# Selecting the experts' tokens per batch half, one half inside attention and one inside the first two expert units

**Profile.** How to read it: one execution, slowest core, us unless ns; L and a number is a source line. 1 busy time by engine, 2 the same in 40 slices (tenths; PEclk the granted TensorE clock), 3 DMA queues, 4 the chain that set the end, 5 groups by cost and what they waited for, 6 DMA issues and landing times.

```text
span 1184.0 us, 19243 instructions
## 1 busy us (share of the span) xinstructions
PE 991.5 (84%) x6998; PEld 825.8 (70%) x6998; DVE 661.5 (56%) x1502; ACT 590.6 (50%) x1105; POOL 732.2 (62%) x658
## 2 busy tenths in 40 slices
PE   0515686988889898887459999999999999999996
PEld 0203355767777777665338888888988888888885
DVE  6768546677777777663635534534544444453441
ACT  0112222777787777786424544544454454454442
POOL 2464233788888878888233765756666665665654
PEclk9967788999999999896669999999999999999999
DMA  8112677797798788711313554454554555554433
GB/s 212 71 71 72 124 138 170 125 131 146 138 140 140 132 151 139 122 36 40 115 54 89 103 107 112 86 108 112 111 103 111 101 95 111 117 99 107 81 54 36
DMA packets 105951, 127.62 MB, mean 108 GB/s; under 512 B 12288, under 2 KB 92160, under 8 KB 104832
## 3 DMA queue, kind: packets, MB, share of 16 engines
q1 hardware_dynamic: 81280, 92.81, 36.5%
q0 software_dynamic: 24576, 33.57, 17.3%
HBM read 79.67 MB, written 46.14 MB: 106 GB/s over the span
## 4 chain that ended last, share of the span: by engine, by line
PE 48%; DVE 2%; POOL 1%; issue 1%; DMA 0%; ACT 0%; POOLq 0%; ACTq 0%
PE y_ps L1170 15%; PE gate_ps L1156 15%; PE value_ps L1156 15%; PE xT_ps L1137 2%; DVE top_index L1310 1%; DVE top L1304 1%; DVE work L1312 0%; PE gate_ps L1179 0%; POOL out L1112 0%; POOL x_rows L1101 0%; DMA x_rows<-normed_scratch,slot_row 0%; DMA rw2s<-in_L_ffn_router_w 0%; ACT xg_hi L1203 0%; DVE L L1302 0%; DVE rw_shifted L1294 0%
## 5 line engine op out<-in xcount | busy, mean ns | idle before, releaser
L1112 POOL DMA_INDIRECT out<-y_rows,slot_row x128 | 202.9, 1585 | 192.3 <-ACT y_rows L1216 163.1
L250 POOL TENSOR_TENSOR probs_k<-probs_full,probs_k 128x512 f16<-128x512 f32 x192 | 223.2, 1170 | 66.1 <-ACT probs_k L652 65.8
L1279 DVE TENSOR_TENSOR hidden<-silu_g,value_ps 128x512 f32<-128x512 f32 x128 | 88.0, 688 | 306.3 <-PE value_ps L1156 171.5
L1224 ACT ACTIVATE silu_g<-gate_ps 128x512 f32<-128x512 f32 x128 | 76.6, 598 | 276.6 <-PE gate_ps L1156 276.6
L1101 POOL DMA_INDIRECT x_rows<-normed_scratch,slot_row x128 | 146.9, 1148 | 56.2 <-issue 38.7
L645 ACT ACTIVATE probs_full<-scoresT_ps,log 128x512 f32<-128x512 f32 x192 | 131.8, 686 | 88.0 <-PE scoresT_ps L476 57.9
L1170 PE MATMUL y_ps<-w_hi,hidden_lo 128*128 128x256 f32 x512 | 144.9, 283 | 0.0
L1170 PE MATMUL y_ps<-w_lo,hidden_hi 128*128 128x256 f32 x512 | 144.9, 283 | 0.0
L1170 PE MATMUL y_ps<-w_hi,hidden_hi 128*128 128x256 f32 x512 | 144.7, 283 | 0.0
L652 ACT ACTIVATE probs_k<-probs_full 128x512 f16<-128x512 f32 x192 | 119.7, 624 | 0.0
L1156 PE MATMUL gate_ps<-xg_hi,w_hi 128*128 128x512 f32 x256 | 103.4, 404 | 2.1 <-ACT xg_hi L1203 2.1
(11 more groups left out here) (206 smaller groups left out, 2335.8 us busy)
## 6 DMA issues: line engine op xcount, KB each, us to landing
w_raw<-in_L_ffn_w SPq DMA_DIRECT2D x48, 512.0 KB, 4.1
q_stack<-q_scratch SPq DMA_DIRECT2D x96, 128.0 KB, 4.9
k_stack<-k_scratch SPq DMA_DIRECT2D x96, 128.0 KB, 8.1
x_tile<-in_x SPq DMA_DIRECT2D x4, 1024.0 KB, 5.2
h_scratch<-rec_tile SPq DMA_DIRECT2D x4, 1024.0 KB, 3.9
hacc<-h_scratch SPq DMA_DIRECT2D x4, 1024.0 KB, 5.4
q_scratch<-q_hi SPq DMA_DIRECT2D x16, 256.0 KB, 2.2
q_scratch<-q_lo SPq DMA_DIRECT2D x16, 256.0 KB, 2.6
```

Of the source, the lines that this page charges most:

```text
L250: G.tensor_tensor(probs(b, 1, n), pf[N % 3][:].rearrange("p (a q) -> p a q", a=4 if n % 3 == 2 else 2), probs(b, 0, n), ALU.subtract).then ...
L1112: G.indirect_dma_start(out=rows, out_offset=bass.IndirectOffsetOnAxis(ap=idx[:, col:col + 1], axis=0), in_=ys[c][:, j, :], in_offset=None, ...
L1224: A.activation(sg[ft % 2][:], GP[ft % 2][:], ACT.Silu).then_inc(silu_done, 1)
L1279: V.tensor_tensor(hf[ft % 2][:], sg[ft % 2][:], VP[ft % 2][:], ALU.mult).then_inc(hf_done, 1)
```

**Timings so far.**

| | us |
|---|---|
| median of three runs | 1186.17 (1183.14 to 1188.56) |
| the profiled execution | 1185.83 |
| its span, first to last instruction | 1184.00 |
| PE busy in the span | 991.5 (84%) |
| DVE busy | 661.5 (56%) |
| ACT busy | 590.6 (50%) |
| POOL busy | 732.2 (62%) |
| mean granted clock of TensorE | 0.938 of full speed |

**Computes.**

```python
router_logits = silu(hidden_states @ router_w1) @ router_w2
expert_probs = softmax(router_logits.transpose(0, 2, 1), axis=-1)
expert_weights, token_indices = top_k(expert_probs, cap)          # cap = 64 of 256 rows
expert_weights = expert_weights / (expert_weights.sum(-1, keepdims=True) + 1e-09)
expert_inputs = h[token_indices]                                   # per image and expert
out = ((silu(x @ w1) * (x @ w2)) @ w3) * expert_weights            # per expert
output = zeros.at[token_indices].add(out)                          # per image
```

**Modification.**

1. The selection's tiles move out of `experts` into an object `sel`, made by `selection_tiles`. Their memory is that of ring place 0 of the q stacks, which becomes a tile of `mid`; `experts` keeps the room free. `wraw` gets room of its own.
2. `front` selects for images 0 to 7 (row tile r = 0) within its steps: ACT's Silu of four 512-column pieces at step 150; SP's load of `rw2s` at 181, behind the last score product of image 12; POOL's memset and row bases at 182 and the eight shifted copies at 183 to 190; PE's eight logits, two a step, at 192 to 195 into a bank of the scores; DVE's copy at 196 and one round a step at 196 to 203, the index list at 204; at 205 PE's transpose and ACT's two Exps, both behind a wait for the list; at 206 DVE's row numbers and weights; at 208 PE's transpose of the weights, at 209 DVE's copy of them.
3. The slots are laid out anew: a row tile's list is written twice across the columns, so that its transpose puts two images of the same batch half into a slot tile. Half c of a unit is now batch half c.
4. `experts` begins with the gathers of units 0 and 1. The order of units is (e, c) = (0,0), (1,0), (0,1), (1,1), then as before.
5. Images 8 to 15 are selected in `experts`: Silu and logits at its start, three rounds (HEAD) before the low part of unit 0's rows, four rounds between the products of unit 0, the last behind it; the lists, row numbers and weights in unit 1. The turn of unit 2 stands behind unit 1's fourth quarter.
6. Expert 0's weights have their low parts from DVE, expert 1's from POOL behind the first two gathers; expert 1's weights are split at the end of unit 0, expert 2's at the end of unit 3.

```diff
+        with ExitStack() as early:
+            sel = selection_tiles(lambda n, s, d=F32: early.enter_context(nc.sbuf_tensor(n, s, d)), S, E, CAP)
         with ExitStack() as mid:
...
+            QS0 = sbm("q_stack0", [P, J, 2, S], F32R)
...
+def top_round(c, V, sel, r, k, last):
+    src = (sel.wk if k else sel.L)[r]
+    new = sel.top[:, r, 8 * k:8 * k + 8]
+    c.wait()
+    c.step(V.max(new, src[:]))
+    c.wait()
+    if k == 0:
+        c.step(V.tensor_scalar(sel.nm[:, r:r + 1], sel.top[:, r, 0:1], -1.0, None, ALU.mult))
+    c.step(V.max_index(sel.ix[:, r, 8 * k:8 * k + 8], new, src[:]))
+    if not last:
+        c.step(V.match_replace(sel.wk[r][:], new, src[:], BIG))
...
+def slot_rows(V, sel, r, pos, done):
+    for i in range(2):
+        h = slice(64 * i, 64 * i + 64)
+        V.tensor_tensor(sel.idx[h, r], pos[h].rearrange("p (j i e) -> p j i e", j=4, i=2)[:, :, i], sel.base[h, r], ALU.add).then_inc(done, 1)
...
+def top_weights(c, V, sel, r, done):
+    c.step(V.reciprocal(sel.Z[:, r:r + 1], sel.Z[:, r:r + 1]))
+    c.wait()
+    c.step(V.tensor_scalar(sel.et[:, r], sel.et[:, r], sel.Z[:, r:r + 1], None, ALU.mult))
+    c.wait()
+    c.step(V.tensor_reduce(sel.tot[:, r:r + 1], sel.et[:, r:r + 1], AX.X, ALU.add))
...
+    V.tensor_scalar(sel.wt[:, r], sel.et[:, r:r + 1].broadcast_to([P, 2, sel.et.shape[2]]), sel.tot[:, r:r + 1], None, ALU.mult).then_inc(done, 1)
...
+        SILU, LOAD, SHIFT, LOGITS, TOP = 150, 181, 182, 192, 196
+        ROUNDS = CAP // 8
...
+                    if t == SHIFT:
+                        g.wait_ge(st_ps, NB * 13)
+                        G.memset(sel.rw2p[:], 0.0).then_inc(rw2_done, 1)
+                        for i in range(2):
+                            G.iota(sel.base[64 * i:64 * i + 64], pattern=[[8 * S, 2], [2 * S, 4], [0, E]], base=i * S, channel_multiplier=0,
+                                   allow_small_or_imprecise_dtypes=True).then_inc(base_done, 1)
...
+                    if 0 < t - SHIFT <= 8:
+                        i = t - SHIFT - 1
+                        G.tensor_copy(sel.rw2p[:, i, i * E:(i + 1) * E], sel.rw2s[:]).then_inc(rw2_done, 1)
+                        g.wait_ge(rw2_done, 2 + i)
...
+                    if t == LOAD:
+                        sp.wait_ge(st_ps, NB * 13)
+                        sp.dma_start(sel.rw2s[:], rw2).then_inc(rw2_in, 16)
...
+                    if 0 <= t - LOGITS < 4:
+                        n = t - LOGITS
+                        pe.wait_ge(hid_done, n + 1)
+                        if n == 0:
+                            pe.wait_ge(rw2_done, 9)
+                            pe.wait_ge(s_max, NB * B)
+                        for b in (2 * n, 2 * n + 1):
+                            ins = pe.matmul(SR[0][:, 0:S], sel.rw2p[:, b], rh[:, b * S:(b + 1) * S], start=(b == 0), stop=(b == 7))
...
+                    if t == TOP + ROUNDS + 1:
+                        pe.wait_ge(lists_done, 1)
+                        pe.transpose(SR[1][:, 0:P], sel.ixf[:, 0].rearrange("p i s -> p (i s)"), ident[:]).then_inc(pos_ps, 1)
+                    if t == TOP + ROUNDS + 4:
+                        pe.wait_ge(w_done, 1)
+                        pe.wait_ge(idx_done, 2)
+                        pe.transpose(SR[1][:, P:2 * P], sel.wt[:, 0].rearrange("p i s -> p (i s)"), ident[:]).then_inc(w_ps, 1)
...
+                    if t == SILU:
+                        act.wait_ge(rh_done, 8)
+                        for n in range(4):
+                            A.activation(rh[:, 512 * n:512 * (n + 1)], rh[:, 512 * n:512 * (n + 1)], ACT.Silu).then_inc(hid_done, 1)
+                    if t == TOP + ROUNDS + 1:
+                        act.wait_ge(lists_done, 1)
+                        A.activation(sel.ex[:], sel.L[0][:], ACT.Exp, bias=sel.nm[:, 0:1], accum_out=sel.Z[:, 0:1]).then_inc(ex_done, 1)
+                        A.activation(sel.et[:, 0], sel.top[:, 0], ACT.Exp, bias=sel.nm[:, 0:1]).then_inc(et_done, 1)
...
+                    if t == TOP:
+                        v.wait_ge(lg_ps, 1)
+                        tp.step(V.tensor_copy(sel.L[0][:], SR[0][:, 0:S]))
+                    if 0 <= t - TOP < ROUNDS:
+                        top_round(tp, V, sel, 0, t - TOP, t - TOP == ROUNDS - 1)
+                    if t == TOP + ROUNDS:
+                        tp.wait()
+                        V.tensor_copy(sel.ixf[:, 0], sel.ix[:, 0:1].broadcast_to([P, 2, CAP])).then_inc(lists_done, 1)
+                    if t == TOP + ROUNDS + 2:
+                        v.wait_ge(pos_ps, 1)
+                        v.wait_ge(base_done, 2)
+                        slot_rows(V, sel, 0, SR[1][:, 0:P], idx_done)
+                        v.wait_ge(ex_done, 1)
+                        v.wait_ge(et_done, 1)
+                        top_weights(tp, V, sel, 0, w_done)
...
+    SEQ = [(0, 0), (1, 0), (0, 1), (1, 1)] + [(e, c) for e in range(2, E) for c in range(2)]
+    HEAD = 3
...
+        sb("selection_room", [P, 4096])
...
             def gather(U):
+                e, c = SEQ[U]
+                if U >= 2:
                     g.wait_ge(xt_ps, U - 1)
+                if U == 2:
+                    g.wait_ge(idx_done, 2)
...
-            g.wait_ge(idx_done, 1)
             gather(0)
             gather(1)
+            for m in range(3):
+                g.wait_ge(whi, 3 + m + 1)
+                G.tensor_tensor(W[1][m][1][:], raw[m][:], W[1][m][0][:].bitcast(F32), ALU.subtract).then_inc(w1_lo, 1)
...
+                    if U == 1 and ft == 0:
+                        pe.wait_ge(lists_done, 1)
+                        pe.transpose(XP[0][:, 0:P], sel.ixf[:, 1].rearrange("p i s -> p (i s)"), ident[:]).then_inc(pos_ps, 1)
+                    if U == 1 and ft == 1:
+                        pe.wait_ge(w_done, 1)
+                        pe.transpose(XP[1][:, 0:P], sel.wt[:, 1].rearrange("p i s -> p (i s)"), ident[:]).then_inc(w_ps, 1)
+                    if ft == (3 if U == 1 else 1) and U + 1 < NU:
                         turn(U + 1)
...
             for U in range(NU):
                 unit(U)
+                if U == 0:
+                    act.wait_ge(lists_done, 1)
+                    A.activation(sel.ex[:], sel.L[1][:], ACT.Exp, bias=sel.nm[:, 1:2], accum_out=sel.Z[:, 1:2]).then_inc(ex_done, 1)
...
+                    if U == 0:
+                        top_round(c1, V, sel, 1, HEAD + ft, HEAD + ft == ROUNDS - 1)
+                    if U == 1 and ft == 0:
+                        v.wait_ge(pos_ps, 1)
+                        slot_rows(V, sel, 1, XP[0][:, 0:P], idx_done)
...
+            v.wait_ge(lg_ps, 1)
+            c1.step(V.tensor_copy(sel.L[1][:], YP[0][:, 0, :]))
+            for m in range(3):
+                weight_lo(0, m)
+            for k in range(HEAD):
+                top_round(c1, V, sel, 1, k, False)
             for kt in range(KT):
                 x_lo(0, kt)
```

More of the change, by code:

```diff
@@ new lines, in selection_tiles @@
+def selection_tiles(sb, S, E, CAP):
+    s = Selection()
+    s.rw2s = sb("rw2s", [P, E])
+    s.rw2p = sb("rw2_shifted", [P, 8, P])
+    s.L = [sb(f"logits{r}", [P, S]) for r in range(2)]
+    s.wk = [sb(f"work{r}", [P, S]) for r in range(2)]
+    s.top = sb("top", [P, 2, CAP])
+    s.ix = sb("top_index", [P, 2, CAP], U32)
+    s.ixf = sb("top_index_f", [P, 2, 2, CAP])
+    s.nm = sb("neg_max", [P, 2])
+    s.ex = sb("ex", [P, S])
+    s.et = sb("ex_top", [P, 2, CAP])
+    s.wt = sb("top_weight", [P, 2, 2, CAP])
+    s.Z = sb("Z", [P, 2])
+    s.tot = sb("tot", [P, 2])
+    s.base = sb("row_base", [P, 2, 4, E])
+    s.idx = sb("slot_row", [P, 2, 4, E], U32)
+    s.ws = sb("slot_weight", [P, 2, 4, E])
+    return s
@@ L1006, in _, with experts @@
             ticks(CUT[1], LAST + 1)
-def experts(nc, rh, rw2, w1, w2, w3, hn_dram, out, ident, dims):
+def experts(nc, rh, sel, w1, w2, w3, hn_dram, out, ident, dims):
     B, S, D, E, F, CAP = dims
@@ L1129, in turn @@
             def turn(U):
-                e, c = U // 2, U % 2
                 if U:
@@ L1232, in unit @@
                 hidden_hi(U, FT - 1)
-                if e + 1 < E:
-                    for m in ((0, 1), (2,))[c]:
-                        weight_hi(e + 1, m)
-            for n in range(B // 2):
+                for en, m in splits(U):
+                    weight_hi(en, m)
+            for n in range(4, 8):
                 A.activation(rh[:, 512 * n:512 * (n + 1)], rh[:, 512 * n:512 * (n + 1)], ACT.Silu).then_inc(hid_done, 1)
@@ L1240, in _ @@
                 weight_hi(0, m)
-            for r in range(R):
-                act.wait_ge(nm_done, r + 1)
-                A.activation(ex[:, r], L[:, r], ACT.Exp, bias=nm[:, r:r + 1], accum_out=Z[:, r:r + 1]).then_inc(ex_done, 1)
-            act.wait_ge(lists_done, 1)
-            for r in range(R):
-                A.activation(et[:, r], top[:, r], ACT.Exp, bias=nm[:, r:r + 1]).then_inc(et_done, 1)
-            act.wait_ge(ws_done, 1)
             for kt in range(KT):
@@ L1257, in _ @@
         def _(v):
```

(33 more changed lines are left out.)

182 lines of the change are left out of this document (79 added, 103 removed).

**Outcome.** Change in run time: -0.82%.

| | before | after |
|---|---|---|
| median, us | 1184.79 (1183.14 to 1188.56, four runs) | 1175.49 (1175.17 to 1176.16, four runs) |
| span of the profiled execution, us | 1184.0 | 1173.5 |
| mean granted clock of TensorE | 0.938 | 0.945 |

The ratio of the times is 0.9918, 95% interval 0.9891 to 0.9944: 9.3 us less. Forecast were 1177.5 us, 8.7 less, between 1167 and 1187.

A forecast was written before the change was run, and what follows sets the result against it. The handover's chain of waits was taken as paid in full, with POOL and ScalarE pacing attention. -24.0 handover, +1.3 units 0 and 1, +14.0 attention gave -8.7 us: 1177.5 us, 8 in 10 between 1167 and 1187.

The forecast's parts named there:

- The handover: Between attention and experts: path to the first product falls from 40.84 to 16.9 us, a gain of 24.0.
- Silu: Attention step 150, ScalarE: four Silus and two table loads lengthen attention by 3.5 us, bounds 2.5 and 4.7.
- POOL: Attention steps 182 to 190: memset, iotas and eight copies lengthen attention by 2 us, bounds 0.8 and 3.5.
- the logits: Attention steps 192 to 195, TensorE: eight logits lengthen attention by 2.5 us, bounds 0 and 5.2.
- The search: Attention from step 196, VectorE: rounds, list and weights lengthen attention by 6.0 us, bounds 4.0 and 14.4.
- the list at step 205: Attention: TensorE and ScalarE wait for the index list, with waits of several us around the eight MAX8.
- rival A: Attention swallows more of the moved work: 5 us of delay, 1168.5 us in all; chance 0.16.
- Rival B: Attention's loop hides nothing, each insertion stops the other engines for its whole length: 1192 us; chance 0.09.
- Units 0 to 2: Experts' first units: the second search's work there adds 1.3 us, 0 if all fits, 6 if inputs come late.
- From unit 2 on nothing changes: Experts: no added time from unit 2 onward.
- 0.3 late: Unit 0: with a search round per quarter, VectorE's last low part comes some 0.3 us late for TensorE.
- rival C: Search of images 8 to 15 bounds units 0 to 2 through late lists or weights: 5 us, 1182; chance 0.14.

The follow-up runs named there:

- e4: Changed kernel with one search round instead of three ahead of the experts' first product, first two weights' low parts earlier, unit 0's rounds behind its hidden low parts; 1174.76 us.
- c4: c3 with attention's eight search rounds back at eight steps in a row, as in the changed kernel; 1167.79 us, ratio to before 0.9840.
- c3: c2 with unit 2's transposes and high and low parts later in unit 1, and the second split of expert 1's weights on VectorE; 1164.9 us, ratio 0.9817.
- e5: Changed kernel with Silu of images 0 to 7 made from exponentials on ScalarE and add, reciprocal and product on VectorE, without a table switch; 1185.57 us.
- c2: c1 without e5's edit; first split of expert 1's weights a quarter of unit 0 earlier, third on VectorE in unit 1; 1167.44 us, ratio 0.9850.
- c1: Changed kernel with e4's and e5's edits, POOL's part at kernel start, rounds every second step, another round behind the head, unit 3's gather earlier; 1175.07 us, ratio 0.9909.
- e6: Changed kernel with twenty extra 512-column matmuls in TensorE's idle time ahead of the experts' first product; 1178.77 us.
- e1: Changed kernel without the four Silus of images 0 to 7 at step 150 and their two table loads; 1173.93 us.

**Why the prediction was right, and where its steps were off.**

**The handover: right, 16.87 for 16.9, by two terms that were not.** The logits were copied 7.67 us behind the handover (7.1 in the sum). The weights were not there "by 8 us": with the gathers beside them they landed up to 7.68 us after issue, for 4.3 in the earlier trace rows, and the last high part was done at 9.7. The low parts (3.5), the rounds (4.08 for 4.3) and the low part of x (1.28) stood in a row on VectorE as in the sum, so the late weights hid behind the logits.

**Silu: 4.44 for 3.5.** The sign came: POOL's longest wait behind the Silu was 2.99 us, for ScalarE. The size holds a thing that the sum put at nothing: TensorE's clock fell behind the Silu, and with a mean clock of 0.88 the stretch took 27.37 us, with 0.94 in three profiles 26.63 to 26.65, which is 3.7 and close to the forecast (in e4, at 0.94, it took 27.99). So how much of the 1.10 us of cover was there stays open. The Trainium skill (ScalarE: Activation LUTs, What ACT_TABLE_LOAD costs) adds a drain to each switch. The trace disagrees, with 1.30 us from each load to the operation behind it.

**POOL: 2.75 for 2, the logits: 0.65 for 2.5.** The first is inside its bounds; 2 us lies in the 1.9 to 3.0 that the runs show. For the logits I took a value half way between the bounds. What is left for them lies near the lower one, where TensorE's lead over ScalarE covers them; that it was this lead is not shown.

**The search: 3.27 for 6.0, below the lower bound of 4.0.** This is the term that was most in error. I let the two waits of one layer norm, 7.7 us, fill with rounds, and added two for the list. The rounds overlap the waits of more than one image. (The copy and two rounds, 533.44 to 536.66, began ahead of the cut at 536.34; they cost nothing there, for the sum of image 13 comes 18.90 us behind that of 12 in c4 with eight rounds in a row as in c3 with one in two steps.) VectorE's waits for POOL from image 13 to the last activation, before and after (in total, times, longest):

```profile
DVE vector_ps L805 <- POOL rstd_pow L245: 9.3, 3, 4.2
DVE stats L791 <- POOL hacc L292: 8.6, 3, 3.8
```

```profile
DVE vector_ps L922 <- POOL rstd_pow L321: 5.1, 2, 4.2
DVE stats L908 <- POOL hacc L381: 3.6, 2, 2.2
```

So 9.2 of 17.9 us of these waits were filled, while VectorE's busy time in the stretch rose from 13.76 to 23.92. What is paid shows on TensorE, which waited for VectorE's outputs as it had not before:

```profile
PE out_ps L597 <- DVE rden L895: 5.8, 3, 2.0
```

And the list at step 205 held up nobody for "several us": TensorE waited 0.28, ScalarE not at all. So rival A had nearly the right size for VectorE (4.0) and the wrong one for ScalarE: VectorE, busy 36% of this stretch before, took 10.2 us for 3.3; ScalarE, busy 78% around step 150, took 4.8 for 4.4. Rival B was right for ScalarE's size alone.

**Units 0 to 2: 3.48 for 1.3.** "From unit 2 on nothing changes" and "0.3 late" failed; this is rival C's mechanism, at 2.2 us more than forecast where the rival's time (1182) has 4.5 more. Unit 0 lost 2.04, most of it in its output products (7.52 us for 5.75): two operations of VectorE were slow beside POOL's split of the weights, and TensorE waited 1.11 for the first of them.

```profile
612.87 7.56 POOL L1247 TENSOR_TENSOR w_lo<-w_raw,w_hi 128x1024 fp32r<-128x1024 f32 x3 [22.30 <-ACT w_hi L1327]
613.54 2.28 DVE L1393 TENSOR_TENSOR hidden_lo<-hidden,hidden_hi 128x512 fp32r<-128x512 f32 x1
615.75 0.42 DVE L112 MAX8 top<-work 128x8 f32<-128x256 f32 x1
616.73 1.43 DVE L1424 CAST top_index_f<-top_index 128x128 f32<-128x128 uint32 x1
```

Without POOL beside them they take 0.68 and 0.22; MAX8 between them is no slower. Unit 1 lost 0.89, with the two transposes and 0.38 of wait for the weights. Unit 2 lost 0.55: unit 3's gather stood on POOL behind unit 0's scatter, and TensorE waited 0.3 for its rows.

So the time was met by its largest term, which came out exact with two of its parts off, and by two errors of 2.9 and 2.2 us against each other. That the sum lies within 0.6 us of the result is luck to that extent.

**What to carry to other kernels.**

Work that moves into a pipelined loop is priced engine by engine, and busy shares alone do not give the price. Here it was paid almost whole on ScalarE, which feeds the others, and by a third on VectorE where that waits in its own queue, in pieces of 1.4 us under waits of up to 4.2; in pieces of 3.3 us, in the steady part of the loop (e5), it cost 13.2 us. Count the waits over all images that the pieces overlap, and look at the clock of each stretch that is compared. When a path in front of TensorE is shortened, look at the clock of what follows, and at what now ends last. Here the next gains were one round in two steps and fewer rounds ahead of the first product, then the order of VectorE's queue in the first units.

**What the runs showed of the hardware.**

- **VectorE beside POOL.** Beside POOL's subtraction of 128 x 1024 a VectorE subtraction of two SBUF tiles took 2.25 to 2.29 us instead of 0.69, a cast 1.04 to 2.40 instead of 0.22; MAX8 (0.42) and the product that reads PSUM (0.68 in c2 and c3) kept their time. The Trainium skill (SBUF — State Buffer, Who interferes with whom) has the rule: an operation of VectorE with two SBUF inputs contends with one of POOL that reads SBUF, a cast can, and the one that comes second is blocked until the other's instruction ends. These runs agree: in the changed kernel the slow subtraction ended at 615.82 and the cast at 618.16, just behind the ends of POOL's first two subtractions at 615.27 and 618.08. c3 moves the split from beside them.
- **Reciprocal.** 3.32 us for 512 columns, against 0.68 for a product and 0.41 to 0.57 for an addition of a constant.
- **TensorE's clock.** After idleness of 7.25 us the first products of unit 0 ran at 1.2 GHz and cost 2.9 us; with the idleness filled they ran at 2.4. With 2.06 to 2.16 us of idleness the clock held in e4, c2 and c3 and fell in c1 and c4; with 2.77 it fell in e6. What decides there stays open.
- **A distance of 24.5 us.** In seven of these profiles (the changed kernel's among them) one of the images 1 to 8 lies 24.5 us behind the one before instead of 22.95, not always the same one; in e4 and e6 image 1 lies 25.1 and 25.7 behind. In those of before, e1, e5 and c1 none does. In all nine the mean granted clock of that distance is 0.86 to 0.93, and 1.00 in every other distance of these images. What made the clock fall there was not tried. It moves single runs by 1.5 us and more, which is why steps are compared within a stretch here. The distance of the changed kernel:

```profile
405.60:430.10 24.50, 21.89 (x220) 18.22 (x219) 17.60 (x51) 17.88 (x36) 19.11 (x20) 0.93 0.75 132
```
